# One exponential over two score units, with four score banks and three slots

**Profiler page.** How to read it: one execution, slowest core, us unless ns; L and a number is a source line. 1 busy time by engine, 2 the same in 40 slices (tenths; PEclk the granted TensorE clock), 3 DMA queues, 4 the chain that set the end, 5 groups by cost and what they waited for, 6 DMA issues and landing times. The chain is left out here.

```text
span 563.4 us, 13565 instructions; the slowest of 8 cores (557.9 to 563.4 us)
## 1 busy us (share of the span) xinstructions
PE 456.0 (81%) x5222; PEld 333.1 (59%) x5222; DVE 402.0 (71%) x980; ACT 258.6 (46%) x588; POOL 150.5 (27%) x127
## 2 busy tenths in 40 slices
PE   2694959896799879969798979868894886489996
PEld 0262537664576657757586758656573554367774
DVE  3999887886975898469849894938981324786663
ACT  0102345563544564436444653536562767255331
POOL 1714470151312422140406040602000002344410
PEclk9998698898879998999799989979996989579999
DMA  8759476476047602580178015900493760000000
GB/s 178 212 117 131 90 96 74 73 106 80 3 91 93 75 2 88 72 98 3 30 123 106 3 23 103 131 2 4 96 121 43 256 209 3 1 1 0 1 1 16
DMA packets 19750, 41.60 MB, mean 74 GB/s; under 512 B 11807, under 2 KB 12863, under 8 KB 18791
## 3 DMA queue, kind: packets, MB, share of 16 engines
q1 hardware_dynamic: 19687, 40.73, 42.8%
HBM read 30.82 MB, written 9.77 MB: 72 GB/s over the span
## 5 line engine op out<-in xcount | busy, mean ns | idle before, releaser
L612 ACT ACTIVATE probs<-scores 128x400 f32<-128x400 f32 (+1 forms) x384 | 175.9, 504 | 156.6 <-PE scores L1004 155.0
L688 DVE TENSOR_REDUCE mx<-slot 128x1 f32<-128x482 f32 (+1 forms) x312 | 191.7, 648 | 51.1 <-PE slot L924 50.2
L924 PE MATMUL slot<-k_r,Qm 128*128 128x482 f32 (+1 forms) x312 | 151.7, 524 | 11.8 <-DVE mx L688 7.7
L1004 PE MATMUL scores<-Qp,Kp 99*128 99x200 bf16 (+1 forms) x768 | 126.6, 265 | 2.9 <-ACT probs L612 2.7
L1018 PE MATMUL o_ps<-probs,V 128*9 128x100 f32 (+1 forms) x3072 | 92.1, 262 | 20.9 <-issue 20.9
L1004 PEld LDWEIGHTS scores<-Qp,Kp 99*128 99x128 bf16 (+1 forms) x768 | 62.5, 107 | 49.6 <-issue 25.0
L1018 PEld LDWEIGHTS o_ps<-probs,V 128*9 128x9 f32 (+1 forms) x3072 | 65.7, 94 | 41.6 <-issue 29.4
L924 PEld LDWEIGHTS slot<-k_r,Qm 128*128 128x128 f32 x312 | 65.7, 216 | 30.6 <-DVE mx L688 22.8
L494 POOL TENSOR_TENSOR key_space<-key_space 128x482 f32<-128x482 f32 (+1 forms) x24 | 26.6, 1107 | 124.6 <-DVE key_space L681 124.6
L507 POOL TENSOR_TENSOR Qm<-q,columns 128x1600 fp32r<-128x1600 f32 x8 | 23.0, 2872 | 136.8 <-DVE q L715 136.8
L561 ACT ACTIVATE V<-slot 128x256 f32<-128x256 f32 (+1 forms) x48 | 18.5, 386 | 44.1 <-PE slot L918 43.9
(11 more groups left out here) (213 smaller groups left out, 607.7 us busy)
## 6 DMA issues: line engine op xcount, KB each, us to landing
Kp<-kscr SPq DMA_DIRECT2D x48, 361.0 KB
kscr<-key_space SPq DMA_DIRECT2D x8, 1083.0 KB, 8.0
expert_space<-in_f_wgu SPq DMA_DIRECT2D x1, 4096.0 KB, 16.4
ctx<-in_ctxT SPq DMA_DIRECT2D x4, 541.5 KB, 14.8
expert_space<-in_f_w SPq DMA_DIRECT2D x1, 2048.0 KB, 19.1
Qp<-qscr SPq DMA_DIRECT2D x96, 12.5 KB
qscr<-qs SPq DMA_DIRECT2D x8, 75.0 KB, 4.3
rows<-in_rows SPq DMA_DIRECT2D x1, 266.0 KB, 7.7
```

What stands on the lines that cost most here:

```text
L612: nc.scalar.activation(probs[0:w, n % NP_], scores[0:w, n % NE, 0:QW], ACT.Exp).then_inc(exped, 1)
L688: now_read(nc.vector.tensor_reduce(mx[:, part, i:i + 1], slot_of(step, kind, n)[:, 0:CUT[part + 1] - CUT[part]], AX.X, ALU.max), step, kin ...
L924: last = nc.tensor.matmul(slot[:, 0:CUT[part + 1] - CUT[part]], rounded(Qm[:, j % 2, cols(i // NTH, P)]), rounded(k_r[:, j % 2, CUT[part]: ...
L1004: last = nc.tensor.matmul(scores[0:KW[n], unit % NE, cols(a, 2 * NQ)], Kp[0:ROWS + SH, nb, g, KS[n]:KS[n] + KW[n]], Qp[0:ROWS + SH, nb, co ...
```

**Old kernel.**

| | before |
|---|---|
| time, median of 3 runs | 566.75 us (565.63 to 567.29) |
| the profiled execution's own time | 565.18 us |
| its span on the slowest core | 563.4 us (cores 557.9 to 563.4) |
| TensorE matmul busy | 456.0 us (81%) |
| TensorE weight load busy | 333.1 us (59%) |
| VectorE busy | 402.0 us (71%) |
| ScalarE busy | 258.6 us (46%) |
| GpSimd busy | 150.5 us (27%) |

**Reference program.**

```python
def _L0_xattn_ref(query, key, value, Wq, bq, Wk, bk, Wv, bv, Wo, bo):
    q = (query @ Wq + bq).reshape(B, Nq, NUM_HEADS, HEAD_DIM).transpose(0, 2, 1, 3)
    k = (key @ Wk + bk).reshape(B, Nk, NUM_HEADS, HEAD_DIM).transpose(0, 2, 1, 3)
    v = (value @ Wv + bv).reshape(B, Nk, NUM_HEADS, HEAD_DIM).transpose(0, 2, 1, 3)
    attn = jnp.einsum('bhqd,bhkd->bhqk', q, k) * SCALE
    attn = jax.nn.softmax(attn, axis=-1)
    out = jnp.einsum('bhqk,bhkd->bhqd', attn, v)
    out = out.transpose(0, 2, 1, 3).reshape(B, Nq, QUERY_DIM)
    return out @ Wo + bo

x = x + jnp.tanh(g_xattn[0]) * _L0_xattn_ref(_layernorm(x), ctx_768, ctx_768, ...)
x = x + jnp.tanh(g_ffn[0]) * _L0_ffn_ref(_layernorm(x), ...)
x = x + jnp.tanh(g_xattn[1]) * _L1_xattn_ref(_layernorm(x), ctx_768, ...)
x = x + jnp.tanh(g_ffn[1]) * _L1_ffn_ref(_layernorm(x), ...)
```

**Modification.** One exponential covers two units.

Every second unit issues one exponential over two neighbouring score banks into two neighbouring buffers; `exped` counts pairs of units. The score banks become four, and the slots three.

```diff
--- before.py
+++ after.py
@@ -46,7 +46,7 @@
 UNITS = KT * QUADS
 CUT = [0, 482, 964, NK]
 NTH = len(CUT) - 1
-NE, NP_ = 3, 8
+NE, NP_ = 4, 8
 
 
 MROWS = H * NQ
@@ -84,7 +84,7 @@
 
 
 
-NSLOT = 4
+NSLOT = 3
 M_START, M_END, T_AT, N_START = 0, 33, 38, 39
 K_SPLIT_AT = (6, 9, 12)
 FIRST_AT = {("X", 0): 8, ("Q", 0): 9}
@@ -606,10 +606,12 @@
                     for s in range(UNITS):
                         if main(step) is not None:
                             n, w = UNITS * step + s, KW[s // QUADS]
-                            act.wait_ge(scored, n + 1)
-                            if n >= NP_:
-                                act.wait_ge(pv_done, n - NP_ + 1)
-                            nc.scalar.activation(probs[0:w, n % NP_], scores[0:w, n % NE, 0:QW], ACT.Exp).then_inc(exped, 1)
+                            if n % 2 == 1:
+                                act.wait_ge(scored, n + 1)
+                                if n >= NP_:
+                                    act.wait_ge(pv_done, n - NP_ + 1)
+                                nc.scalar.activation(probs[0:w, n % NP_ - 1:n % NP_ + 1], scores[0:w, n % NE - 1:n % NE + 1, 0:QW],
+                                                     ACT.Exp).then_inc(exped, 1)
                         if s == O_AT - 1 and ended(step) is not None:
                             act.wait_ge(pv_done, UNITS * step)
                             nc.scalar.activation(oT[:], o_ps[:, 0:QW], ACT.Copy).then_inc(o_evac, 1)
@@ -998,7 +1000,7 @@
                         pe.wait_ge(pack_in[nb], PACKS * (j // 2 + 1))
                         pe.wait_ge(shift_in[nb], 16 * (j // 2 + 1))
                     if unit >= NE:
-                        pe.wait_ge(exped, unit - NE + 1)
+                        pe.wait_ge(exped, (unit - NE) // 2 + 1)
                     for a in range(2):
                         g = 2 * q + a
                         last = nc.tensor.matmul(scores[0:KW[n], unit % NE, cols(a, 2 * NQ)],
@@ -1013,7 +1015,7 @@
                         pe.wait_ge(o_evac, j)
                     if q == 0 and n % 2 == 0:
                         wait_read(pe, j - 1, "V", n // 2)
-                    pe.wait_ge(exped, unit + 1)
+                    pe.wait_ge(exped, unit // 2 + 1)
                     for a in range(4):
                         last = nc.tensor.matmul(o_ps[32 * a:32 * a + HD + 1, cols(q, NQ)], V[0:KW[n], j % 2, n, 4 * q + a, :],
                                                 probs[0:KW[n], unit % NP_, cols(a, NQ)],
```

**After the run.** New time over old: 1.0253, so slower.

The changed kernel takes 581.56 us (580.02 to 589.47) where the kernel before took 566.97 us in the same runs: 14.6 us longer, a ratio of 1.0253 with a 95% interval of 1.0218 to 1.0288.

A forecast was written before the change was run, and what follows sets the result against it. The prediction took nearly balanced TensorE and VectorE, coupled by the ring of slots, to bound most of the attention passes. A 15 us loss less a 9 us gain made 6 us over 566.75 us: 572 us, range 557 to 588.

The forecast's parts named there:

- The step on the slot: Attention passes: with three slots hiccups of TensorE or VectorE reach the other one block sooner, costing 15 us.
- The fifth: Attention passes: an estimated increase in the 73 us of mutual TensorE and VectorE waits, taken as 15 us.
- the gain, put at 9 us: Mainly last passes, 390 to 470 us: fourth bank lifts most weight-load waits for probabilities, half of 18 us in all.
- The step on ScalarE: Attention passes: ScalarE idles 155 us before its exponentials, so the 192 fixed parts saved are mostly off the path.
- The rival that the prediction named: Attention passes: three slots still cover hiccups, loss 3 us, gain 15 us, about 555 us; chance of faster 0.28.

**Why the direction came out and the size did not.**

**What the time was lost to.** The prediction said slower, 572 us; it was 581.6. The cause is the lost slot. With three slots in place of four, and neither the long exponential nor the fourth score bank, the kernel took 581.8 us, 14.8 us over the kernel before, and the whole change costs 14.6. The ring of slots is the queue between TensorE, which fills blocks, and VectorE, which takes their maximum; in the five attention passes that lose the time, the second to the sixth of eight, the matmuls were busy 85% and VectorE 77% of the time before. The changed kernel's timeline shows how one block less is felt (start us, us, engine, line, operation; the idle time before it in brackets):

```profile
346.54 1.15 PE L926 MATMUL slot<-k_r,Qm 128*128 128x482 f32 x2
...
347.32 1.01 DVE L725 TENSOR_TENSOR qs<-qr,qs 128x100 bf16<-128x100 f32 x1
...
348.25 0.27 DVE L704 TENSOR_SCALAR mT<-slot 13x128 bf16<-13x128 f32 x1
...
348.87 0.43 DVE L707 CAST mT<-mr 13x128 bf16<-13x128 f32 x1
...
349.28 0.46 PE L926 MATMUL slot<-k_r,Qm 128*128 128x480 f32 x1
349.34 0.28 DVE L708 TENSOR_TENSOR mT<-mr,mT 13x128 bf16<-13x128 f32 x1
349.55 1.77 DVE L690 TENSOR_REDUCE mx<-slot 128x1 f32<-128x482 f32 x3
...
350.24 0.37 PEld L956 LDWEIGHTS slot<-ident,expert_space 100*128 100x128 f32 x4 [0.80 <-DVE mx L690]
350.24 0.56 PE L956 MATMUL slot<-ident,expert_space 100*128 100x100 f32 x4 [0.50 <-DVE mx L690]
```

VectorE is away on other work until 349.55. The fill that starts at 349.28 is the third unread block, so all three slots are taken, and the next fill, of the expert transposes, waits for the first of the reads: weight loads 0.80 us, matmuls 0.50. The weight loads of such transposes wait 6.4 us in all for a maximum; with four slots they waited for none. Over all fills, the weight loads' waits for a maximum rose from 19.7 to 32.6 us in the five passes when the slot alone was taken. That VectorE's reads are what makes a slot dear was tested by shortening them: what the loss of the fourth slot costs fell from 14.8 us with reads of 650 ns to 5.1 us with 401 ns and 1.6 us with 215 ns. A shorter read frees the slot sooner, and it also lightens VectorE, which with four slots was busy 71% of the span with whole reads, 62% with halves and 53% with eighths. Which of the two does it, the hold of a slot or the load of its reader, these runs do not separate.

**The step on the slot was right, its size in good part luck.** The prediction put the loss of a slot at 15 us, a fifth more of the 73 us that TensorE's weight loads and VectorE wait for each other; the slot alone measured 14.8. That a missing slot lets a hiccup of either engine reach the other sooner is what the rows show. The fifth was a guess: these two waits rose by 24.8 us, a third (VectorE's for a block from 50.2 to 69.3 us, the weight loads' for a maximum from 22.8 to 28.5), and no run shows that such a sum comes off the end one for one.

**The step that failed is the gain, put at 9 us.** The prediction took the 18 us that weight loads wait for probabilities as TensorE's own time, and supposed that half of it would come off the end. The fourth bank and the longer exponential together brought 0.3 us, nothing clear of the intervals: 581.6 with them, 581.8 with three slots alone. The waits did go, from 18.2 to 7.1 us, but they were hardly on the path. In the kernel before, the last passes read like this (layout as above):

```profile
435.41 1.63 PE L1004 MATMUL scores<-Qp,Kp 99*128 99x200 bf16 x8
435.96 1.69 ACT L612 ACTIVATE probs<-scores 128x400 f32<-128x400 f32 x4 [1.35 <-PE scores L1004]
436.52 0.13 PEld L1004 LDWEIGHTS scores<-Qp,Kp 99*128 99x128 bf16 x2 [0.31 <-ACT probs L612]
```

The weight load waits 0.31 us, to 436.52, but the matmuls ahead of it run on without a gap from 435.41 to 437.04. The row nearest to the gain is that of the matmuls, which waited 2.7 us in the whole span for a score bank to come free, all of it in the last two passes:

```profile
PE scores L1004 <- ACT probs L612: 2.7, 11, 0.3
```

The Trainium skill ("TensorE: Matmul & The Clock Gate", the section "Step-by-step: what each phase is for") says that the next tile's weights load while this tile's matmul runs. The trace agrees: that load, from 436.52 to 436.65, lies inside the matmuls' run, and its wait of 0.31 us leaves no gap there. In the last two passes, where half of the gain was hoped for, the kernel with three slots took 67.2 us as a mean of the cores, with the fourth bank too 65.7 and with the pair as well 66.8; before it was 68.5. The bank took away 5.1 us of the weight loads' waits there and all 2.7 us of the matmuls' (core 3), and gave about 1.5 us. With the pair 1.1 us of that is gone again; that it starts only when its second unit is scored may be why, which is not shown.

**The step on ScalarE was right.** The prediction called what the longer exponential saves there mostly off the path. ScalarE's busy time on the exponentials fell from 175.9 to 157.5 us, its wait for scores rose from 155 to 164 us on the slowest cores, and the time did not fall: pairing at equal banks and slots went from 580.1 to 581.6 us, inside the intervals.

**The rival that the prediction named did not come about.** It had three slots still covering the hiccups, because a lighter ScalarE empties its slots sooner, and the time at 555 us. The lighter ScalarE did not help: three slots lose 14.8 us with the old exponentials, and 14.6 with the new ones and the fourth score bank.

**What to carry to other kernels.**

Before moving a PSUM bank from one ring to another, ask of each ring how much of the weight loads' wait shows in the matmuls' row too. Here it was 2.7 of 18.2 us for the score banks, where relief brought next to nothing, and in the five passes 10.6 of 19.7 us for the slots, where one bank less cost 14.8. That is a sign of which ring is tight and not a price: with three slots the weight loads' waits for a maximum rose by 12.9 us, the matmuls' by 5.6, and the passes by 14.2.

The worth of a buffer in a ring also depends on how long its reader's reads are. With three slots and reads of half a block (which leaves out half of the maximum) the kernel took 560.2 us, less than the 565.2 us with four slots and whole reads. So where no bank can be had, a faster read is worth looking for. A saving on an engine that idles 155 us ahead of the very instruction brought nothing here.

**What was not expected.**

Consecutive exponentials overlap in the profile. Before, 384 of 504 ns would make 193.5 us, but the busy time is 175.9; after, 192 of 836 ns make 160.5 us and the busy time is 157.5. By the means the longer instruction saves 33 us of ScalarE, by busy time 18.4. The Trainium skill ("Perfetto Trace Analysis", the section "Optimizing Scalar/DVE Operations") says that a profiled latency holds about twice the overhead that keeps the engine busy, since the other half overlaps with the next instruction; this trace agrees in kind, with 18 of 194 us overlapped.

TensorE's matmuls show as busy 256.9 us after and 246.8 us before for the same 3253 instructions of the five passes, at nearly the same granted clock (0.93 and 0.94). With three slots alone it is 255.9 us at 0.94. So a rise in busy time is no sign of more work, and most of the loss stands in the matmuls' busy time and not in their idle time. What fills it is not shown; that matmuls whose weights come late are counted as busy would fit.
